# One-hot columns of a recommendation kernel compared as tensor with tensor instead of tensor with scalar

### What does this kernel compute?

```python
e = jnp.stack([tbl_0[ids[:, 0]], ..., tbl_25[ids[:, 25]]], axis=1)   # 2048 x 26 x 128
combined = jnp.concatenate([dense_features[:, None, :], e], axis=1)
interactions = jnp.einsum('bfd,bgd->bfg', combined, combined)
interactions_flat = interactions[:, _IU0, _IU1]                        # upper triangle, 351
z = jnp.concatenate([dense_features, interactions_flat], axis=1)
h = jnp.concatenate([z, r_dense_features], axis=1)                     # 607
h = jnp.maximum(h @ W_top1 + b_top1, 0.0)                              # 512
h = jnp.maximum(h @ W_top2 + b_top2, 0.0)                              # 256
y = h @ W_top3                                                         # 1
```

### What does the change do?

The comparison takes two tensors: the ids, as before, and the int32 row number of the partition, repeated 512 times by an access pattern of step zero. The float copy of the row numbers, its buffer and its semaphore go. The number, the shape and the place of the comparisons stay.

```diff
-        row_of = sb("row_of", [P, PICK_CHUNKS])
...
-        row_of_ready = sem("row_of_ready")
...
-                    nc.vector.tensor_scalar(onehot[:, n % RING, :], ids_bc[0:PICK_K, k, :], row_of[0:PICK_K, c:c + 1], None,
-                                            ALU.is_equal).then_inc(onehot_ready, 1)
+                    nc.vector.tensor_tensor(onehot[:, n % RING, :], ids_bc[0:PICK_K, k, :],
+                                            row_int[0:PICK_K, c:c + 1].to_broadcast([PICK_K, 2 * COLS]), ALU.is_equal
+                                            ).then_inc(onehot_ready, 1)
...
-            nc.vector.tensor_copy(row_of[:, :], row_int[:, :]).then_inc(row_of_ready, 1)
-            dve.wait_ge(row_of_ready, 1)
```

### What does the profiler show before the change?

One profiled execution on the slowest core, in us unless ns is written; L12 is line 12 of the kernel. 1 busy time (PEld: TensorE's weight loads), 2 busy tenths in 40 slices (PEclk: granted clock), 3 DMA queues, 4 the chain that ended last, 5 costly groups with the idle time before them and its releaser, 6 DMA issues.

```text
span 426.8 us, 7303 instructions
## 1 busy us (share of the span) xinstructions
PE 370.1 (87%) x2848; PEld 345.3 (81%) x2848; DVE 167.1 (39%) x362; ACT 170.3 (40%) x408; POOL 295.4 (69%) x295
## 2 busy tenths in 40 slices
PE   0449979999989998899979997999999998999347
PEld 0448879888989898889979897998999898989236
DVE  2559623615263336425262327305172327311011
ACT  1145545216522473217613472216623472327211
POOL 5878777777777877777777777777777777771000
PEclk9978989999999999999999999699999999999859
DMA  7899414494246714482345414781257614310310
GB/s 186 193 247 265 113 51 131 108 85 129 82 144 88 137 51 154 97 125 74 105 139 89 117 56 156 98 143 57 74 155 90 128 56 154 84 49 20 94 45 0
DMA packets 37391, 46.61 MB, mean 109 GB/s; under 512 B 19551, under 2 KB 29415, under 8 KB 37358
## 3 DMA queue, kind: packets, MB, share of 16 engines
q1 hardware_dynamic: 25891, 26.00, 31.3%
q0 software_dynamic: 9216, 18.89, 15.4%
q10 hardware_dynamic: 2251, 1.26, 1.1%
HBM read 37.27 MB, written 8.86 MB: 108 GB/s over the span
## 4 chain that ended last, share of the span: by engine, by line
POOL 64%; issue 19%; PE 11%; DMA 4%; ACTq 1%; SPq 1%; DVE 0%; ACT 0%
POOL rows L306 64%; PE dot_ps L353 3%; PE tail_ps L378 2%; PE pick_ps L333 2%; PE tail_ps L386 2%; DMA scratch<-dots 1%; DMA rows<-in_tbl,idx 1%; PE feat_ps L319 1%; PE tail_ps L372 1%; DMA idx<-in_ids 1%; ACTq L193 1%; SPq L205 1%; DMA h<-scratch 1%; PE tail_ps L391 0%; ACT dots L551 0%
## 5 line engine op out<-in xcount | busy, mean ns | idle before, releaser
L306 POOL DMA_INDIRECT rows<-in_tbl,idx x288 | 294.6, 1023 | 90.1 <-issue 86.9
L333 PE MATMUL pick_ps<-onehot,parts 125*128 125x256 f32 x1024 | 138.0, 295 | 19.8 <-DVE parts L466 19.0
L333 PEld LDWEIGHTS pick_ps<-onehot,parts 125*128 125x128 f32 x1024 | 131.7, 201 | 20.8 <-issue 16.0
L442 DVE TENSOR_SCALAR onehot<-ids_bc,row_of 125x512 fp32r<-125x512 int32 x256 | 109.9, 491 | 97.9 <-PE pick_ps L333 89.0
L353 PE MATMUL dot_ps<-feats 128*118 128x108 f32 x1024 | 123.6, 272 | 2.3 <-issue 1.3
L353 PEld LDWEIGHTS dot_ps<-feats 128*118 128x118 f32 x1024 | 114.3, 185 | 10.7 <-issue 6.4
L551 ACT COPY dots<-dot_ps 54x216 f32<-54x216 f32 x256 | 85.4, 334 | 41.1 <-PE dot_ps L353 34.6
L319 PE MATMUL feat_ps<-ident,rows 128*128 128x128 f32 x288 | 44.3, 277 | 19.0 <-DMA rows<-in_tbl,idx 18.9
L540 ACT COPY feats<-pick_ps 128x512 f32<-128x512 f32 x32 | 26.0, 814 | 82.8 <-PE pick_ps L333 82.8
L319 PEld LDWEIGHTS feat_ps<-ident,rows 128*128 128x128 f32 x288 | 33.0, 143 | 21.6 <-DMA rows<-in_tbl,idx 21.6
L378 PE MATMUL tail_ps<-pairs_hi,w_hi 117*128 117x256 f32 x96 | 34.3, 357 | 13.1 <-DVE pairs_lo L460 13.1
(11 more groups left out here) (26 smaller groups left out, 105.1 us busy)
## 6 DMA issues: line engine op xcount, KB each, us to landing
ids_bc<-in_ids_t SPq DMA_DIRECT2D x32, 256.0 KB, 10.1
scratch<-dots SPq DMA_DIRECT2D x30, 182.2 KB
rows<-in_tbl,idx POOLq DMA_INDIRECT x288, 3.0
dots<-in_tbl SPq DMA_DIRECT2D x6, 448.0 KB
scratch<-dots SPq DMA_DIRECT2D x30, 87.8 KB
h<-scratch SPq DMA_DIRECT2D x90, 27.0 KB
dense_t<-in_dense SPq DMA_DIRECT2D x8, 128.0 KB
rows<-in_tbl SPq DMA_DIRECT2D x2, 448.0 KB
```

Of the source, the lines that this page charges most:

```text
L306: pool.indirect_dma_start(out=rows[:, i, slot, :], out_offset=None, in_=tables[f][:, :], in_offset=bass.IndirectOffsetOnAxis(ap=idx[:, t, ...
L333: mm = pe.matmul(pick_ps[:, s % 2, t * COLS:(t + 1) * COLS], parts[:, 2 * k + t, part, c, :], onehot[:, n % RING, t * COLS:(t + 1) * COLS] ...
L442: nc.vector.tensor_scalar(onehot[:, n % RING, :], ids_bc[0:PICK_K, k, :], row_of[0:PICK_K, c:c + 1], None, ALU.is_equal).then_inc(onehot_r ...
```

### How long did it take before?

| | us |
|---|---|
| median of 3 runs | 433.55 (432.44 to 434.3) |
| the profiled execution, its own time | 428.94 |
| its span | 426.8 |
| PE busy | 370.1 (87%) |
| POOL busy | 295.4 (69%) |
| ACT busy | 170.3 (40%) |
| DVE busy | 167.1 (39%) |

### Faster or slower?

New time over old: 0.985, so faster.

The changed kernel took 425.94 us (425.56 to 428.25, 4 runs) against 433.0 us before on the same chip: a ratio of 0.985, 95% interval 0.980 to 0.990, or 7 us.

What follows compares the result with a forecast made beforehand. The prediction took POOL's gather stream and TensorE, nearly level, to bound the kernel, with room on VectorE. It summed 433.55 - 17 (TensorE's waits for rows) + 3 (picks) + 2 (start) = 421.5 us, predicting 421 us, range 411 to 435 us.

Steps and rivals of the forecast that it cites:

- The gathers limit and VectorE's time doesn't: Steady part: POOL's gathers and TensorE run nearly level; VectorE has room, so most of some 53 us more goes into its waits.
- The scalar comparison holds up gathers: Gathers beside the present comparisons: 1.28 us, against 0.94 us beside a tensor-tensor operation, so the present form holds GpSimd up.
- The tensor-tensor form doesn't hold them up: Gathers beside the new comparisons: 0.94 us each in place of the mean of 1.023 us, 24 us less for 288.
- The way to the other side: Repeated row number, read from SBUF, still holds up GpSimd; a third of 53 us reaches gathers: 448 us; slower, chance 0.18.
- The term of the sum: Gathers lose 24 us; TensorE can use only its 18.9 us of waits for gathered rows, counted as 17 us saved.
- The price: Slower comparisons cost 0.4 us a duo in the picks, 3 us, and 2 us at the start, before the tables' splitting.

### Why the forecast had the right sign and too large a gain

The cause, as measured. The indirect gathers on GpSimd feed TensorE, and a VectorE comparison that runs beside them can hold them up. With the comparison kept tensor-tensor but its row numbers in PSUM, so that it reads SBUF once, the gathers' busy time fell from 292.2 to 276.7 us and the kernel took 415.3 us, against 425.9 us for the change and 433.0 us before, with VectorE as loaded as in the change (156.8 against 161.8 us of comparisons). The change holds up fewer gathers (37 of the 288 took over 1.0 us, against 75 before), but each for longer, 0.54 us in place of 0.30 us. In the two profiles the holds so came to 20 us in place of 22 us, and that small difference is what they show of the gain.

That the gathers pass their holds on to the kernel is seen in all eight profiles, those of the experiments included. From the first gather to the last, the idle time of GpSimd between them is 87.5 us each time, so little else than their durations moves the end of the last one. It ended at 386.1 us before and 383.8 us after, at 408.7 us in a kernel whose comparisons cover 480 columns, and at 368.5 us with the row numbers in PSUM. From there to the end of the kernel it was 39.6 to 42.4 us, and 43.1 and 46.5 us in the two kernels of under 416 us, where the gathers are no longer all that limits.

Point by point:

- The gathers limit and VectorE's time doesn't: right. VectorE's comparisons grew from 109.9 to 161.8 us (53 us more was forecast, 52 came), and the kernel got faster. With scalar comparisons of 32 columns, 52.1 us in all, the kernel took 414.6 us, within 1 us of the 415.3 us with 156.8 us of comparisons that read their row numbers from PSUM.
- The scalar comparison holds up gathers: right. Undisturbed, a gather takes 0.94 us, and up to 1.28 us with only scalar comparisons beside it.
- The tensor-tensor form doesn't hold them up: wrong, and this is the step that failed. It was read off one pair of rows, a gather of 0.94 us that had started 0.02 us after a tensor-tensor operation of 1.28 us. The next tensor-tensor operation of the same stretch, 27.60 to 28.82, already spoke against it: the gather that started beside it at 28.02 took 1.71 us. The clearest case, with no comparison near, came a few us on, and it was overlooked too:

```profile
37.96 1.23 DVE L466 TENSOR_TENSOR parts<-dots,parts 125x1024 fp32r<-125x1024 f32 x1 [0.19 <-ACT parts L576]
38.29 1.72 POOL L306 DMA_INDIRECT rows<-in_tbl,idx  x1 [0.30 <-issue]
```

The gather starts 0.33 us into the operation, which ends at 39.19; the gather ends at 40.01, 0.82 us later. In the changed kernel 36 of 37 long gathers end 0.80 to 0.84 us after the end of a tensor-tensor operation. The Trainium skill, SBUF — State Buffer, Who interferes with whom, says that a VectorE instruction with two SBUF inputs contends with a GpSimd instruction that reads SBUF, because the second input comes through the shared read interface. The trace agrees: with the second input in PSUM, what the gathers with only comparisons beside them took above 0.945 us each fell from 14 us in all to under 0.2 us.
- The way to the other side, that the repeated row number is a second read of SBUF and still holds up GpSimd, had the mechanism right. Its size was wrong for 512 columns: a third of the 53 us was to reach the gathers (which makes 451 us, not the 448 us stated), but at this width most gathers start at a moment when they are not held. With 480 columns in the same form, and less work on VectorE, the kernel did take 451.4 us, 20 us more than the 431.3 us of before beside it. That the change came out faster at all is thus luck of the width, and not the reason that was given.
- The term of the sum: 24 us less of gathers and 17 us of time were forecast. Measured: 2.4 us less of gathers in the two profiles, and 7 us of time. Had the holds of the comparisons really gone, the 17 us would have been right: with the row numbers in PSUM the gathers lost 17.9 us against before, and the kernel 16 to 18 us (415.3 us, against 431.3 us beside it and 433.0 us beside the change). The 5 us charged for slower comparisons didn't come. The rest of the 24 us stays with the other tensor-tensor operations.
- The price: 5 us were charged for slower picks and a later start. It was too high: kernels with 156.8 and with 52.1 us of comparisons, both free of the holds, were 0.7 us apart. The first dot product did start 4.5 us later (51.6 against 47.1 us), but TensorE then no longer waited 2.4 us for rows in the second tile, and by the picks of the next duo it stood at 68.0 against 67.6 us. The scalar form in the first duo only (the first two tiles of 128 samples) brought the first dot product back to 46.1 us, and the kernel took 429.0 us: the early start of TensorE gained nothing. Its price alone is not isolated, since the gathers of the first two tiles were held longer there (7.0 us in all above 0.945 us each, against 5.3 us).

Why the long holds are so few. It depends on where in a comparison a gather starts. In the five profiles with comparisons that read SBUF twice (the changed kernel in two runs, 480 and 528 columns, and the kernel with the scalar form in the first duo only), 168 gathers started 0.026 to 0.45 us after the start of a comparison, by times exact to 0.001 us, and all but one, at 0.026 us, were held. Of the 335 that started within 0.05 us before a comparison or up to 0.025 us after it, 3 were. With the row numbers in PSUM 87 gathers started in the first of these two stretches, and none was held.

At 512 columns the gathers fall into the second stretch, where they go free. A comparison starts every 0.60 us when nothing holds it, and its record overlaps the next by 0.08 us. A gather held by one ends 0.82 us after it, and the next gather starts 0.30 us later: 1.12 us after that end, just when the next comparison but one starts (1.20 less 0.08). Here it does, in the changed kernel:

```profile
29.42 0.72 DVE L440 TENSOR_TENSOR onehot<-ids_bc,row_int 125x512 fp32r<-125x512 int32 x1
29.42 0.95 POOL L304 DMA_INDIRECT rows<-in_tbl,idx  x1 [0.30 <-issue]
```

The gather isn't held. The comparison is, by 0.04 us (0.72 in place of 0.68 us), so that two of them take 1.25 us, as a gather with its 0.30 us does, and both go in step. At 480 columns two comparisons take 1.14 us, and the same gather starts 0.06 us into the third:

```profile
260.07 0.64 DVE L442 TENSOR_TENSOR onehot<-ids_bc,row_int 125x480 fp32r<-125x480 int32 x1
260.13 1.40 POOL L306 DMA_INDIRECT rows<-in_tbl,idx  x1 [0.30 <-issue]
```

It is held to the end, and this repeats. 57 gathers took 1.35 to 1.45 us, all gathers together 317.0 us, and the kernel 451.4 us, with less work on VectorE. At 528 columns a gather in a train starts some 0.03 us before a comparison and isn't held, and the kernel took 426.2 us again.

What stays open: the two profiles differ by 3.4 us of span, 2.3 us of it the end of the last gather, while the medians differ by 7 us. The profiled run of the kernel before took 428.94 us, less than any other run of it (429.7 to 435.3 us in all series), so its trace may have fewer or shorter holds than the usual run has; how the usual run looks wasn't seen. The granted clock of TensorE was 0.964 in it, and 0.952 to 0.956 in 19 of the 20 runs of that kernel in the later series, against 0.959 to 0.968 in all runs of the changed one; whether this is a part of the 7 us or follows from TensorE's longer waits isn't shown. How a scalar comparison holds a gather was not tried either. In the trace of before, a gather that started 0.10 us or more into one ended 0.82 us after its end, as with the tensor-tensor form, or 0.91 us after it, one gather excepted; where the 0.09 us come from is open. So is why three or four gathers of a kernel are held through several operations.

### What carries over to other kernels?

When GpSimd issues gathers with indices in SBUF, ask of each VectorE operation beside them how many reads of SBUF it makes; putting a small second operand into PSUM gave some 10 us here, more than the change of form, and the comparisons got no slower (677 against 695 ns). A few tenths of a microsecond of hold can lock two engines into a good or a bad rhythm, so a small change of width can cost 25 us; look at the spread of an instruction's durations, not only at its mean. And before a single pair of rows is taken as a rule, look for the pair that contradicts it.

### What was not expected of the hardware?

- A tensor-tensor comparison with both inputs in SBUF holds an indirect gather that starts from 0.03 us after its own start on, until its end; of 335 that started within 0.05 us before to 0.025 us after it, 332 went free. The gather of 24.36 in the changed kernel took 1.90 us beside an operation of 1.23 us, in place of 0.94 us.
- It doesn't hold the other way round. The Trainium skill, SBUF — State Buffer, SBUF: two separate sides, has it that whichever of the two starts first gets the shared ports for the whole instruction and the other fully blocks. For VectorE first the trace agrees, with the ends 0.82 us apart; with a gather at the same moment or first it doesn't. The comparison that started with a gather of 0.95 us took 0.72 us in place of 0.68 us, and at 528 columns one that started 0.04 us after a gather took 0.70 us, as its neighbours did.
- A held gather need not get its turn at the next gap: with the scalar form in the first duo only one took 3.45 us, through two operations of 1.21 and 1.22 us and beyond; in the changed kernel the longest took 3.13 us inside a train of tensor-tensor comparisons.
- 480 columns of comparison cost 25 us more than 512, and 528 cost the same as 512.
